# Attention on one core: one of five max tiles goes through ScalarE in f16 and is folded on VectorE

**Trace summary.** How to read it: one execution, slowest core, us unless ns; L and a number is a source line. 1 busy time by engine, 2 the same in 40 slices (tenths; PEclk the granted TensorE clock), 3 DMA queues, 4 the chain that set the end, 5 groups by cost and what they waited for, 6 DMA issues and landing times. The chain is left out here.

```text
span 2661.3 us, 59055 instructions
## 1 busy us (share of the span) xinstructions
PE 2397.6 (90%) x18056; PEld 1262.4 (47%) x18056; DVE 2041.1 (77%) x4455; ACT 1481.0 (56%) x2000; POOL 1016.0 (38%) x1249
## 2 busy tenths in 40 slices
PE   6669999999999999999999999999724999999990
PEld 3314333433433343333333333432623888888890
DVE  6688998998998998998999899992561656555554
ACT  4406666666666666666666666667222444444443
POOL 6733323422442243233323322433327343322274
PEclk9858999999999999999999999999856999999995
DMA  8796111111011012011111111100235222221154
GB/s 265 278 225 267 33 36 32 34 32 38 20 40 45 16 34 54 16 28 47 29 25 40 34 27 36 30 1 1 71 128 179 90 78 84 86 78 39 35 96 137
DMA packets 161396, 190.74 MB, mean 72 GB/s; under 512 B 36776, under 2 KB 138152, under 8 KB 158952
## 3 DMA queue, kind: packets, MB, share of 16 engines
q1 hardware_dynamic: 131080, 122.74, 16.0%
q0 software_dynamic: 15984, 42.09, 5.0%
q10 hardware_dynamic: 14064, 22.55, 2.9%
HBM read 114.87 MB, written 72.03 MB: 70 GB/s over the span
## 5 line engine op out<-in xcount | busy, mean ns | idle before, releaser
L776 DVE TENSOR_REDUCE part<-mx_ps 128x1 f32<-128x512 f32 (+1 forms) x2048 | 1240.5, 651 | 125.3 <-PE mx_ps L548 99.6
L718 ACT ACTIVATE prob<-sc_ps 128x1024 f32<-128x1024 f32 x1024 | 992.3, 1021 | 467.4 <-PE sc_ps L573 277.9
L548 PE MATMUL mx_ps<-kmax,qop 96*128 96x512 f16 (+3 forms) x2400 | 712.0, 350 | 30.8 <-DMA qop<-scratch_qk 26.9
L585 PE MATMUL acc<-prob,vals 128*32 128x512 f32 x4096 | 545.5, 605 | 6.9 <-POOL prob L847 5.9
L819 POOL TENSOR_SCALAR_AFFINE_SELECT prob<-prob 128x256 f32<-128x256 f32 x256 | 103.9, 406 | 1012.0 <-ACT prob L718 1012.0
L548 PEld LDWEIGHTS mx_ps<-kmax,qop 96*128 96x128 f16 x2400 | 210.2, 98 | 575.4 <-DVE part L776 330.6
L1398 PE MATMUL gu<-xh,half 128*128 128x256 f16 (+1 forms) x3744 | 392.1, 260 | 5.8 <-DVE xh L1506 5.8
L573 PE MATMUL sc_ps<-qop,kexp 97*128 97x512 f16 (+3 forms) x1280 | 360.3, 347 | 4.0 <-ACT joint L718 0.8
L1398 PEld LDWEIGHTS gu<-xh,half 128*128 128x128 f16 x3744 | 329.8, 98 | 43.4 <-issue 8.6
L570 PE MATMUL sc_ps<-qop,kexp 97*128 97x512 f16 (+3 forms) x1152 | 329.3, 349 | 1.6 <-ACT prob L718 1.3
L1524 DVE SCALAR_TENSOR_TENSOR hid<-gu,ball,act_out 128x256 f32<-128x256 f32 (+1 forms) x312 | 140.3, 450 | 218.3 <-ACT act_out L1451 215.2
(11 more groups left out here) (158 smaller groups left out, 2074.8 us busy)
## 6 DMA issues: line engine op xcount, KB each, us to landing
qop<-scratch_qk SPq DMA_DIRECT2D x480, 64.0 KB, 2.3
scratch_qk<-stg SPq DMA_DIRECT2D x16, 1028.0 KB, 4.3
scratch_xs<-zero POOLq DMA_DIRECT2D x24, 528.0 KB, 14.4
raw<-in_w ACTq DMA_DIRECT2D x12, 1024.0 KB, 10.6
scratch_ys<-zero POOLq DMA_DIRECT2D x23, 512.0 KB, 35.9
xin<-scratch_xs SPq DMA_DIRECT2D x41, 256.0 KB, 2.8
scratch_vs<-vst SPq DMA_DIRECT2D x16, 512.0 KB, 4.8
scratch_ys<-yout SPq DMA_DIRECT2D x29, 256.0 KB
```

The costliest lines, as they stand in the source:

```text
L548: last = nc.tensor.matmul(bank[:, col:col + width], q(cls), kmax[0:NSPLIT, h, run[0] * P:run[0] * P + width], start=True, stop=True, skip_ ...
L585: last = nc.tensor.matmul(acc[32 * h:32 * h + 32, :], vals[:, key_block(c, step), h, :], prob[:, (2 * step + h // 2) % NP, h % 2, :], star ...
L718: nc.scalar.activation(into, sc_ps[:, pair, :, :], ACT.Exp, scale=SCALE).then_inc(exped, 1)
L776: nc.vector.reduce_max(into, mx_ps[:, pos % NM, 0:width], AX).then_inc(slot_free, 1)
```

**Old kernel.**

| | before |
|---|---|
| time, median of 3 runs | 2656.77 us (2656.38 to 2662.16) |
| profiled execution: time / span | 2663.12 us / 2661.3 us |
| TensorE busy in the span | 2397.6 us (90%) |
| VectorE busy | 2041.1 us (77%) |
| ScalarE busy | 1481.0 us (56%) |
| GpSimd busy | 1016.0 us (38%) |
| mean granted TensorE clock | 0.942 of full speed |
| attention chunks that ended from 700 to 1700 us | 19 |
| GpSimd issues the DMAs that zero the scratch tensors | 175.18 to 199.96 us, 47 DMAs |
| first join of the diagonal part on GpSimd | from 208.83 us |

**Computes.**

```python
term1 = jnp.einsum('bhqd,bhkd->bhqk', Q, K)
term2 = jnp.einsum('bhqd,kd->bhqk', Q, r)
term3 = jnp.einsum('hd,bhkd->bhk', u, K)[:, :, None, :]
term4 = jnp.einsum('hd,kd->hk', v, r)[None, :, None, :]
scores = (term1 + term3 + _rel_shift(term2 + term4)) / sqrt(dk)
attn = jax.nn.softmax(scores, axis=-1)
out = jnp.einsum('bhqk,bhkd->bqhd', attn, V).reshape(B, S, H * dv)
```

**Change tried.** Of each group of five max tiles the first (k = 0) is no longer reduced by VectorE. ScalarE copies it from its PSUM bank into one of eight places of `taken`, in f16, and frees the bank; it does so between its exponentials, in the places where TensorE's list puts the tile. Once four such tiles are there, behind the third tile of every fourth group, VectorE folds them by elementwise maxima of halves: 4x256, 4x128 and 4x64 columns, the last into `folded`. At the end of a chunk one reduction over 16x64 columns gives the first column of `part` for all groups. The semaphore that counted free banks is replaced by one for each reader. Two smaller parts: `masked`, a result that nobody reads, becomes bf16; and `zero`, the source of the zeroing DMAs, shrinks to a quarter and is read four times over by a broadcast, in runs of 1056 or 1024 bytes.

```diff
-        zero = sb("zero", [P, 4 * XW], F32)
-        masked = sb("masked", [P, 3 * P], F32)
+        zero = sb("zero", [P, XW], F32)
+        masked = sb("masked", [P, 3 * P], BF16)
+        taken = sb("taken", [P, RING, CH], F16)
+        folded = sb("folded", [P, QUAD * QT, P // 2], F16)
...
-        slot_free = sem("b_slot_free")
+        seen = {"A": sem("b_seen_a"), "V": sem("b_seen_v")}
+        pooled = sem("b_pooled")
+        halved = sem("b_halved")
+        quartered = sem("b_quartered")
+        first_max = sem("b_first_max")
...
+        def entries_due(seq, more, t, part):
+            due = min(len(seq), SLOTS * sum(WEIGHTS[:3 * (t - 1) + part]) // sum(WEIGHTS))
+            if not more:
+                due = len(seq) if t >= 2 else 0
+            if (t, part) < (1, 3):
+                due = min(due, seq.index("output"))
+            return due
+        def reader(entry):
+            return "A" if isinstance(entry, tuple) and entry[1] % 5 == 0 else "V"
...
+        def wait_seen(eng, n, c, last, pos):
+            seq, prev = neighbours(c, last)
+            who = reader(seq[pos] if pos >= 0 else prev[pos])
+            at = count(who, seq[:pos + 1]) if pos >= 0 else -count(who, prev[len(prev) + pos + 1:])
+            eng.wait_ge(seen[who], ahead_of(who, n, last) + at)
...
+        def last_user(c, last, pos):
+            seq, prev = neighbours(c, last)
+            if pos >= NM:
+                return pos - NM
+            users = [k for k in range(len(prev)) if k % NM == pos % NM]
+            return users[-1] - len(prev) if users else None
...
-            def take_bank(n, pos, last):
-                strict = pos == 0 and last != "before"
-                pe.wait_ge(slot_free, number(n, pos, last) + (NM if strict else 1))
+            def take_bank(c, n, pos, last):
+                user = last_user(c, last, pos)
+                if user is not None:
+                    wait_seen(pe, n, c, last, user)
...
+            def take(n, c, last, pos):
+                at, place = take_number(n, c, last, pos)
+                act.wait_ge(slot_full, number(n, pos, last) + 1)
+                act.wait_ge(pooled, at + 1)
+                nc.scalar.activation(taken[:, place, :], mx_ps[:, pos % NM, :], ACT.Copy).then_inc(seen["A"], 1)
...
+                    def take_due(t, part):
+                        due = entries_due(seq, more, t, part)
+                        for pos in range(done[0], due):
+                            if reader(seq[pos]) == "A":
+                                take(n, c, last, pos)
+                        done[0] = max(done[0], due)
+                    for t in range(1, STEPS):
+                        for pair in range(2):
+                            exp_tile(c, n, t, pair)
+                            take_due(t, pair + 1)
+                        take_due(t, 3)
...
+            def fold(n, c, last, pos):
+                seq, prev = neighbours(c, last)
+                i = seq[pos][1] // 5
+                mine = [x for x in prev + seq[:pos] if reader(x) == "A"]
+                at, place = take_number(n, c, last, pos)
+                at, place = at - 1, (place - 1) % RING // QT * QT
+                assert mine[-1][1] // 5 == i and i % QT == QT - 1
+                dve.wait_ge(seen["A"], at + 1)
+                dve.sem_inc(passed_v, 1)
+                some, half = taken[:, place:place + QT, :], CH // 2
+                nc.vector.tensor_tensor(some[:, :, 0:half], some[:, :, 0:half], some[:, :, half:CH], ALU.max
+                                        ).then_inc(halved, QT)
+                dve.wait_ge(halved, at + 1)
+                dve.sem_inc(passed_v, 1)
+                nc.vector.tensor_tensor(some[:, :, 0:P], some[:, :, 0:P], some[:, :, P:half], ALU.max
+                                        ).then_inc(quartered, QT)
+                dve.wait_ge(quartered, at + 1)
+                dve.sem_inc(passed_v, 1)
+                nc.vector.tensor_tensor(folded[:, i - QT + 1:i + 1, :], some[:, :, 0:P // 2], some[:, :, P // 2:P], ALU.max
+                                        ).then_inc(pooled, QT)
...
+                    if k % 5 == 2 and k // 5 % QT == QT - 1:
+                        fold(n, c, last, pos)
                     if entry == (1, NMAX - 1):
-                        dve.wait_ge(slot_free, num + 1 + NM)
+                        wait_seen(dve, n, c, last, pos)
+                        dve.wait_ge(pooled, QUAD * QT * (n + 2) + RING)
+                        nc.vector.tensor_reduce(part[:, :, 0], folded[:, :, :], AX, ALU.max).then_inc(first_max, 1)
+                        dve.wait_ge(first_max, n + 2)
                         nc.vector.tensor_reduce(nmax[:, :], part[:, :, :], AX, ALU.max, negate=True).then_inc(max_done, 1)
...
-                    pool.dma_start(t[r:r + P * 4].rearrange("(p a) n -> p (a n)", p=P), zero[:, 0:4 * t.shape[1]]
+                    pool.dma_start(t[r:r + P * 4].rearrange("(p b) n -> p b n", p=P),
+                                   zero[:, 0:t.shape[1]].unsqueeze(1).to_broadcast([P, 4, t.shape[1]])
```

More of the change, by code:

```diff
@@ L377, in stage_attention @@
         NP = 4
+        RING = 8
         kmax = sb("kmax", [P, QUAD, S], F16)
@@ L444, in number, with count, neighbours, ahead_of @@
             return len(BEFORE) + SLOTS * n + pos
+        WEIGHTS = []
+        for t in range(1, STEPS + 1):
+            WEIGHTS += 2 * [8 if t < STEPS else 4] + [10 if t <= PARTS else 16 if t < STEPS else 0]
+        def entries_due(seq, more, t, part):
[7 more added lines that the diff above has]
+            return "A" if isinstance(entry, tuple) and entry[1] % 5 == 0 else "V"
+        def count(who, seq):
+            return sum(reader(x) == who for x in seq)
+        def neighbours(c, last):
+            if last == "before":
+                return BEFORE, []
+            return body_entries(c, last), entries(True, not (last and c == NCH - 1))
+        def ahead_of(who, n, last):
+            if last == "before":
+                return 0
+            if last and n == NIT * NCH - 1:
+                return count(who, BEFORE) + count(who, entries(True, True)) * (n - 1) + count(who, entries(True, False))
+            return count(who, BEFORE) + count(who, entries(True, True)) * n
+        def wait_seen(eng, n, c, last, pos):
[9 more added lines that the diff above has]
+            return users[-1] - len(prev) if users else None
+        def take_number(n, c, last, pos):
+            seq, _ = neighbours(c, last)
+            inside = count("A", seq[:pos])
+            assert count("A", entries(True, True)) % RING == 0
+            lead = 0 if last == "before" else count("A", BEFORE)
+            if last and last != "before" and n == NIT * NCH - 1:
+                lead += count("A", entries(True, False))
+            return ahead_of("A", n, last) + inside, (lead + inside) % RING
         def key_block(c, step):
@@ L490, in load_q, with send_max @@
                                              src.rearrange("(h r) n -> r h n", h=QUAD)).then_inc(q_in[c], 16)
-            def send_max(c, turned):
-                sp.wait_ge(slot_free, turned + 1 + NM)
+            def send_max(c):
                 for cls in range(3):
@@ L500, in _ @@
                 load_q(0, c)
-            send_max(0, BEFORE.index("maxima"))
+            wait_seen(sp, -1, NCH - 1, "before", BEFORE.index("maxima"))
+            send_max(0)
             def turn(it, last):
@@ L520, in turn @@
                     if "maxima" in seq:
-                        send_max((c + 1) % NCH, number(n, seq.index("maxima"), last))
+                        wait_seen(sp, n, c, last, seq.index("maxima"))
+                        send_max((c + 1) % NCH)
                     if c == 1 and not last:
@@ L604, in emit @@
                     pe.wait_ge(max_done, n + 2)
-                    bank = take_bank(n, pos, last)
+                    bank = take_bank(c, n, pos, last)
                     nc.tensor.transpose(bank[0:QUAD * QT, 0:P], nmax[:, :], ident[:, :]).then_inc(slot_full, 1)
@@ L621, in emit @@
                         pe.wait_ge(kmax_in[k // (QT * 5)], (nit + 1) * 16 * 3)
-                    max_tile(nc_, k // 5, k % 5, take_bank(n, pos, last))
+                    max_tile(nc_, k // 5, k % 5, take_bank(c, n, pos, last))
             def first_scores(it, c, n):
@@ L635, in _ @@
             first_scores(0, 0, 0)
-            WEIGHTS = []
-            for t in range(1, STEPS + 1):
-                WEIGHTS += 2 * [8 if t < STEPS else 4] + [10 if t <= PARTS else 16 if t < STEPS else 0]
             def turn(it, last):
@@ L651, in pace @@
                     def pace(t, part):
-                        due = min(len(seq), SLOTS * sum(WEIGHTS[:3 * (t - 1) + part]) // sum(WEIGHTS))
-                        if not more:
-                            due = len(seq) if t >= 2 else 0
+                        due = entries_due(seq, more, t, part)
                         while done[0] < due:
```

(62 more changed lines are left out.)

**After the run.** The kernel now needs 7.4% more time.

| | before | after |
|---|---|---|
| time, median | 2656.57 us (2653.88 to 2662.16, 4 runs) | 2853.78 us (2851.11 to 2861.25, 4 runs) |
| ratio to before | | 1.0741, 95% interval 1.0728 to 1.0754 |
| profiled execution: time / span | 2663.12 / 2661.3 us | 2861.25 / 2859.4 us |
| TensorE busy | 2397.6 us (90%) | 2427.6 us (85%) |
| VectorE busy | 2041.1 us (77%) | 1991.2 us (70%) |

The change costs 197 us. VectorE has less work than before, and the kernel is slower. The granted clock is not the cause: 0.99 from 700 to 1700 us in both traces. The loss lies in the attention stage and its opening: the last 641 us of the two traces have the same TensorE busy time, 562.25 us each.

A forecast was written before the change was run, and what follows sets the result against it. TensorE was taken to bound attention, held up by three max banks. A saving of 2 to 3 us a chunk less 1 to 2 given back, net 1 us over 32 chunks, gave 2628 us, range 2565 to 2695, 8 in 10.

The forecast's parts named there:

- TensorE bounds the stage.: Attention stage: TensorE has records on for 978 of 1000 us, VectorE for 904, ScalarE for 665, so TensorE bounds it.
- VectorE's work falls from 47.6 to about 44 us a chunk.: Attention chunk: 10.9 us of reductions leave VectorE, folds and join add 7.4 us; 48 us if folds run at reductions' pace.
- ScalarE goes from 35 to 43 us a chunk and nearly no exponential comes late.: Attention chunk: 16 copies of about 0.5 us each bring ScalarE from 35 to 43 us, still under the period.
- The steady steps, where VectorE holds TensorE up, shrink by 2 to 3 us a chunk.: Attention steps where TensorE waits on VectorE: 2 to 3 us a chunk less, because two engines now free banks.
- The 192 and 66 us of waits: Attention stage: max tiles' weight loads on TensorE wait 192 + 66 us on VectorE's reductions, mostly beneath matmuls still running.
- Each fold keeps VectorE from the banks for 1.5 us, and that gives back 1 to 2 us a chunk.: Attention chunk: folds of 1.5 us, the last together with the join before the maxima's transposition, give back 1 to 2 us.
- The other side: bursts and held banks cost 1 us a chunk more than the saving, 2690 us.: Attention stage: bursts and copies holding banks cost TensorE 1 us a chunk beyond the saving, 2690 us; slower given 0.32.
- The sum.: Whole kernel: a net 1 us won in each of 32 chunks, 32 us less, stated as 2628 us.

**Why the prediction was wrong.**

The forecast was 2628 us, faster than the 2656.57 us before, and the kernel takes 2853.78 us. The main cause of the measured outcome: VectorE now does a fold as one stretch of 1.6 to 1.8 us, four times a chunk, and one join of 1.22 us, and frees no PSUM bank meanwhile; TensorE, which works against three banks, stands still for 0.7 to 1.2 us each time and the step gets 0.9 to 1.5 us longer. With those folds alone, VectorE reducing all five tiles as before and ScalarE copying none, the kernel took 170 us more than before; with the folds and the join left out of the change and its copies kept, only 18 us more than before; with three folds of four cut into pieces that run between other tiles, 106 us of the loss came back with all the work still done. With the join alone left out 39 us came back. The other 18 us of the loss came with the copies, 11 of them once at the start.

- *TensorE bounds the stage.* Right, and more strictly than was said.
- *VectorE's work falls from 47.6 to about 44 us a chunk.* Near: a chunk takes 57.9 us on average with the ends of turns, so the window of 1000 us holds 17.3 of them, and VectorE's 788.92 us are 45.6 us a chunk. A fold takes 0.72, 0.43 and 0.36 us by the means, with 0.17 and 0.15 us of waiting between them (11.6 and 10.1 us for 69), 1.8 us together instead of 1.5; from its start to that of the next reduction it is 1.61 us, the median of all; join and final reduction take 1.5 us against 1.4. The Trainium skill, VectorE: DVE Perf Modes, section on the tier table, has `tensor_tensor` at twice its base pace for bf16 in SBUF and `tensor_reduce` at its base pace for every type. The trace agrees, with f16: from 512 to 1024 results the maximum takes 0.68 - 0.42 = 0.26 us more (0.5 ns a result), while reductions take 0.69 - 0.55 = 0.14 us for 128 columns more (1.1 ns each), and that of 1024 f16 columns 1.22 us.
- *ScalarE goes from 35 to 43 us a chunk and nearly no exponential comes late.* Right on the work: 740.57/17.3 = 42.8 us, and a copy is 0.60 us instead of 0.5. With the copies kept and the folds and the join left out the kernel took 18 us more than before, of the 197. About 11 of these are lost once, at the start, and the forecast had no term for it: the first copy stands in ScalarE's program behind its DMA issues, and TensorE waits 15.1 us for that bank (15.2 us in the kernel after). In its trace the chunks then took 9 us more than before and the stages behind them 4 us less.
- *The steady steps, where VectorE holds TensorE up, shrink by 2 to 3 us a chunk.* This is the step that failed first, and it lay in the reading of the profile; the size had no sum behind it either. Plain steps without a fold took 2.96 us before and 2.96 us after, and with the folds out, VectorE's work in five steps fell from 14.00 to 11.42 us and their length from 14.79 to 14.78 us. The 192 and 66 us of waits that the forecast rested on are those of weight loads. With the copies alone and VectorE's work a fifth smaller, weight loads still waited 297 us of 1000, put down to VectorE, to the copies and to issue, each with the same longest wait of 0.8 us, and the time did not fall. Three quarters of the max tiles' weight-load waits before (241 of 320 us from 700 to 1700 us) are waits of 0.84 us right behind the eight values matmuls of a step, and after the same 0.84 us stands there with other releasers. The first line is from the trace before, the others from the trace after:

```profile
1109.01 0.17 PEld L553 LDWEIGHTS mx_ps<-kmax,qop 96*128 96x128 f16 x3 [0.84 <-DVE part L776]
...
1125.69 0.10 PEld L622 LDWEIGHTS mx_ps<-kmax,qop 96*128 96x128 f16 x1 [0.84 <-issue]
...
1138.81 0.10 PEld L622 LDWEIGHTS mx_ps<-kmax,qop 96*128 96x128 f16 x1 [0.84 <-ACT taken L777]
```

  A wait that is the same whoever ends it is the time under the values matmuls, not a bank. The forecast did say that most of it lies beneath matmuls; it should have concluded that all of it may. The matmuls' own waits on max banks were not in the list of before at all; they stand there only after, 87.4 us of 1000.
- *Each fold keeps VectorE from the banks for 1.5 us, and that gives back 1 to 2 us a chunk.* Right in mechanism, mis-sized by three to five times, and the larger of the two errors in time. Four folds cost 0.88, 0.94, 0.89 and 1.47 us, the join 1.03 us: 5.2 us a chunk. The forecast had no figure for what three banks bridge. The timeline after gives it: bank one is filled from 1138.81 on and wanted back at 1141.13 - 0.73 = 1140.40, 1.6 us later. A reduction of 0.55 us right away fits in that with 1 us to spare; one that begins only after a fold, at 1140.52, doesn't.
- *The other side: bursts and held banks cost 1 us a chunk more than the saving, 2690 us.* The right mechanism, with the 2 to 3 us saving still in it that did not exist, so the range ended at 2695 us.
- *The sum.* 1 us for each of 32 chunks, taken off the 2656.77 us before, is 2625 us and not the 2628 that was stated; against an error of 226 us this changes nothing.

**What to carry to other kernels.**

Before relieving an engine because its busy share is 90%, take a stretch with the regular pattern and see whether the bounding engine has any gap of its own there: the matmul's wait counts, the weight load's does not, above all if it has the same length whoever ends it. With a short ring between two engines, it is the longest stretch in which the reader frees nothing, set against what the ring holds in time, that makes a stop; the sum of the reader's work does not. Work that has no deadline is best put between two releases in pieces shorter than the ring's time: here a fold in one piece cost 0.9 to 1.5 us, and the same in pieces of 0.72, 0.42 and 0.35 us cost 0.2 us at most. All these kernels have three banks; that a longer ring would bridge a fold was not shown. And an engine that is given a reader's task in the steady state has it in the opening too: look at what stands ahead of its first turn, here DMA issues that cost TensorE 15 us.

**What was not expected of the hardware.**

The three elementwise maxima, chained by semaphores on one engine, stand 0.15 us apart (1138.91 + 0.68 to 1139.74), about half of what the shortest of them lasts (0.29 us). Between the first and the second it is more in 7 of the 128 folds of the trace after, up to 0.50 us (1125.41 + 0.68 to 1126.59); why stays open. With VectorE's folds on zeros of its own and no copies on ScalarE it was 0.15 us in all 128.

The zeroing DMAs from a source a quarter as large, read four times over, and the two-byte by-product were in every variant and were not run by themselves. With the folds and the join left out the whole rest of the change, these two parts in it, took 18 us more than before; what each of them gives or costs within that is not shown.
